# An attention and routing pipeline with three engines' orders rearranged and filler matmuls added

## Chip, cores and metric

One core of one Trainium2 chip. The metric is the time of one launch in device microseconds; the number given for a kernel is the median of its runs.

## What is computed

A transformer block over 512 sequences of 32 tokens and 128 channels, with a mixture of experts (8 experts, 2 for each token). Cut to what matters:

```
h = layer_norm(x, ln1);  q, k, v = h @ Wq, h @ Wk, h @ Wv          # 4 heads of 32
wei = softmax(causal(q @ k^T * scale));  x = x + (wei @ v) @ Wo + bo
nx = layer_norm(x, ln2)
noisy = nx @ Wr + br + noise * softplus(nx @ Wn + bn)
top 2 of noisy -> softmax over the two;  skip where sigmoid(nx @ Wsk + bsk) > 0.5
out = x + sum over the two experts: gate * (relu(nx @ W1[e] + b1[e]) @ W2[e] + b2[e])
```

## The kernel before, in words

The 16384 tokens are cut into 32 tiles of 512 (`NG` = 32; each is `J` = 4 groups of 128 rows). The first stage (about 14 to 480 us of the span) takes all tiles through attention and routing and scatters each tile's normalised rows, once for each chosen expert, into a table in DRAM. The second stage (about 480 to 720 us) runs the experts over blocks of 512 rows of that table, and the third combines the results. The change touches only the first stage.

The first stage is a software pipeline written out by hand. Every engine runs `step(t, par)` for t = -2 to 34 (`pipeline`, L360); t = 5 to 28 are in a hardware loop of two steps for each turn, the others are written out. In step t an engine works on parts of several tiles: t + 2 (first norm), t + 1 (q, k, v), t (scores and softmax), t - 1 (attention output and its projection), t - 2 (second norm, logits) and t - 3 (top two, row numbers, scatter). Each engine executes its instructions in the order in which they are written in its `step`, and waits at each for the semaphores named ahead of it. All order is therefore that of the text; nothing else plans it.

What each engine does in a step t, with its lines:

- **VectorE** (`step`, L811): adds the projection to the residual, `xres`, L819 (tile t - 2); statistics L830 and their aggregation L835 (tiles t - 2 and t + 2 together), `var_eps` L839; four operations of routing that need the logarithm `nlog` (L844 to L853, tile t - 3); with ScalarE's `rstd0` the Newton step for 1/sqrt, L856 to L861, and `shift` L864; maximum of the scores L870 and `sc_m` L873 (tile t), which read the scores out of PSUM; top two and one-hot rows L879 to L898 (tile t - 3, `hot_any` L898); row sums of the softmax L902, reciprocal L911, `pn` L922 and the transpose `pT` L935 (tile t), with row numbers `rowno` L906, `fill` L915, `rowhot` L917 and `rows_of` L929 (tile t - 3) between them.
- **ScalarE** (`step`, L679): three activations on the noise logits L692 to L696 (t - 3); `hT` L701 (t + 1); logarithm and exponential of the variance L706, L708; `z1` L675 as four activations (t + 2); copy `qT` L718 (t + 1); `probs` L723 (t); copy `kT` L727 (t + 1); `z2` L675, four more (t - 2); `oT` L737 (t - 1); `nT` L743 (t - 2); `v_sb` L749 (t + 1); `pay` L754 (t - 2), which waits until the scatter that read this half of `pay` has landed.
- **TensorE** (`step`, L507): transposes of `z1` L504 (t + 1), which wait for L819 of the same step because they write the same PSUM bank; mask L521 and scores L527 (t), 128 matmuls of 32x32; q L535 and k L538 (t + 1); attention output L547 (t - 1), 128 matmuls of 32x32, which wait for `sc_m` of step t; ranks L558 to L562 (t - 3), which wait for `hot_any`; v L569 (t + 1); transposes of `z2` L504 (t - 2); bias and projection L581, L585 (t - 1), which wait for `oT`; logits L592, L596 (t - 2).
- **GpSimd** (`step`, L1122): two small operations L1128, L1130 and eight indirect DMAs L1135 (t - 3), after `rows_of`.
- **SyncE** loads x two tiles ahead and writes zeros into the result table.

In eight of the steps (t = -2 to 1 and 29 to 32, `splits`, L382) ScalarE and VectorE also cut one expert's weights in two parts (L761, L941), and ScalarE issues four DMAs for it at the start of the next step (L685, L669, L670).

ROUTE = 14 is the number of increments of `s_route` for each tile: 10 is reached with `hot_any`, 14 with `rows_of`. NORM = 7 is that of `s_norm`.

Of the kernel before, what the change touches and what calls it, by code (L numbers as in the profile page):

```python
# [17 lines left out]
ALU = mybir.AluOpType  # L18
# [18 lines left out]
def build(nc, x, noise, ln1_w, ln1_b, ln2_w, ln2_b, Wq, Wk, Wv, Wo, bo, Wr, br, Wn, bn, Wsk, bsk,  # L37
# [32 lines left out]
    with ctx:  # L70
# [10 lines left out]
        zeros = sb("zeros", [P, P])  # L81
        causal = sb("causal", [P, T])
# [418 lines left out]
        def _(pe):  # L501
# [4 lines left out]

            def step(t, par):  # L507
# [8 lines left out]
                if live(n):  # L516
                    apart(pe, (s_k_copied, n + 1),
                              (s_oT_made, n - 1),
                              (s_s_less, n))
                    for h in range(H):  # L520
                        nc.tensor.matmul(ps[:, h, 0:P], ident16[:], mask16[:].rearrange("p j t -> p (j t)"),  # L521
                                         start=True, stop=False)
                    for j in range(J):
                        for b in range(NB):
                            for h in range(H):
                                at = slice(j * P + b * T, j * P + (b + 1) * T)
                                m = nc.tensor.matmul(ps[b * T:(b + 1) * T, h, j * T:(j + 1) * T],  # L527
                                                     qT[h * HS:(h + 1) * HS, at], kT[h * HS:(h + 1) * HS, at],
                                                     start=False, stop=(j == J - 1),
                                                     tile_position=(h * HS, b * T))  # L530
                    m.then_inc(s_s_made, 1)
# [21 lines left out]
                if live(n):  # L553
                    pe.wait_ge(s_route, n * ROUTE + 10)
                    wait(pe, s_route, n * ROUTE)
                    for j in range(J):
                        rank = ps[:, 7, 384 + j * E1:384 + (j + 1) * E1]
                        nc.tensor.matmul(rank, before[:], hot_any[:, j, :], start=True, stop=(j == 0))  # L558
                        for i in range(j):
                            nc.tensor.matmul(rank, ones[:], hot_any[:, i, :], start=False, stop=(i == j - 1))  # L560
                    for j in range(J):
                        m = nc.tensor.matmul(ps[:, 7, 384 + J * E1:384 + (J + 1) * E1], ones[:], hot_any[:, j, :],  # L562
                                             start=(j == 0), stop=(j == J - 1))
                    m.then_inc(s_rank_made, 1)
                n = t + 1
# [6 lines left out]
                n = t - 2  # L572
                if live(n):
                    pe.wait_ge(s_z2, n + 1)
                    wait(pe, s_k_copied, upto(n + 4))
                    transposes(ps[:, 6, :], z2[:, par], s_z2T_made)
# [12 lines left out]
                if live(n):  # L589
                    pe.wait_ge(s_nT_made, n + 1)  # L590
                    wait(pe, s_route, n * ROUTE - 2)
# [73 lines left out]
        def _(act):  # L665
# [13 lines left out]
            def step(t, par):  # L679
                odd = 1 - par  # L680
                if splits(t - 1) is not None:
# [4 lines left out]
                    if e + 1 < E:  # L686
                        load_raw(e + 1)
                n = t - 3
# [14 lines left out]
                which = slice(0 if live(t + 2) else 1, 2 if live(t - 2) else 1)  # L703
                if live(t + 2) or live(t - 2):
                    act.wait_ge(s_norm, (t + 2) * NORM + 3)
                    nc.scalar.activation(log_var[:, which], var_eps[:, which], ACT.Ln).then_inc(s_norm_log, 1)  # L706
                    act.wait_ge(s_norm_log, t + 3)
                    nc.scalar.activation(rstd0[:, which], log_var[:, which], ACT.Exp, scale=-0.5).then_inc(s_norm_r0, 1)  # L708
# [6 lines left out]
                if live(n):  # L715
                    act.wait_ge(s_q_made, n + 1)
                    wait(act, s_s_made, n)
                    nc.scalar.activation(qT[:], ps[:, 4, :], ACT.Copy).then_inc(s_q_copied, 1)  # L718
                n = t
# [4 lines left out]
                n = t + 1  # L724
                if live(n):
                    act.wait_ge(s_k_made, n + 1)
                    nc.scalar.activation(kT[:], ps[:, 6, :], ACT.Copy).then_inc(s_k_copied, 1)  # L727
                n = t - 2
                if live(n):
                    act.wait_ge(s_norm, (t + 3) * NORM)  # L730
                    wait(act, s_z2T_made, n - 1)
                    norm_rows(z2[:, par], 1, n).then_inc(s_z2, 1)
# [75 lines left out]
        def _(dve):  # L808
            ev = nc.vector

            def step(t, par):  # L811
# [28 lines left out]
                n = t - 3  # L840
                if live(n):
                    logit = ps[:, 7, 0:J * LW].rearrange("p (j l) -> p j l", j=J)
                    dve.wait_ge(s_noise_log, n + 1)
                    ev.tensor_scalar(keep[:, bass.ds(n * J, J)], logit[:, :, 2 * E], 0.0, None,  # L844
                                     ALU.is_le).then_inc(s_route, 1)
                    if isinstance(n, int) and n == 0:
                        dve.wait_ge(s_noise_in, 16)
                    ev.scalar_tensor_tensor(spl[:], logit[:, :, E:2 * E], 0.0, nlog[:], ALU.max,
                                            ALU.add).then_inc(s_route, 1)
                    dve.wait_ge(s_route, n * ROUTE + 2)  # L850
                    ev.tensor_tensor(nsp[:], spl[:], tiles(noise_sb, n), ALU.mult).then_inc(s_route, 1)
                    dve.wait_ge(s_route, n * ROUTE + 3)
                    ev.tensor_tensor(noisy[:], nsp[:], logit[:, :, 0:E], ALU.add).then_inc(s_route, 1)  # L853
# [22 lines left out]
                if live(n):  # L876
                    apart(dve, (s_route, n * ROUTE + 4))
# [22 lines left out]
                if live(n):  # L900
                    dve.wait_ge(s_exp_made, n + 1)
                    ev.tensor_reduce(psum_row[:], probs[:], AX.X, ALU.add).then_inc(s_p_sum, 1)  # L902
                n = t - 3
# [4 lines left out]
                n = t  # L908
                if live(n):
                    dve.wait_ge(s_p_sum, n + 1)  # L910
                    ev.reciprocal(prec[:], psum_row[:]).then_inc(s_p_inv, 1)  # L911
                n = t - 3
                if live(n):
                    dve.wait_ge(s_route, n * ROUTE + 11)
                    ev.tensor_tensor(fill[:], fill[:], ps[:, 7, 384 + J * E1:384 + (J + 1) * E1],  # L915
                                     ALU.add).then_inc(s_route, 1)
                    ev.tensor_tensor(rowhot[:], hot[:], rowno[:].unsqueeze(1).to_broadcast([P, K, J, E1]),  # L917
                                     ALU.mult).then_inc(s_route, 1)
                n = t
                if live(n):  # L920
                    dve.wait_ge(s_p_inv, n + 1)
                    ev.tensor_tensor(pn[:], probs[:], prec[:].unsqueeze(3).to_broadcast([P, H, J, T]),  # L922
                                     ALU.mult).then_inc(s_p_norm, 1)
                n = t - 3
                if live(n):
                    dve.wait_ge(s_route, n * ROUTE + 13)
# [152 lines left out]
        def _(pool):  # L1079
# [9 lines left out]
            g.memset(one[:], 1.0)  # L1089
            g.memset(zeros[:], 0.0).then_inc(s_zeros_set, 1)  # L1090
# [92 lines left out]
```

## Time and profile before

| | us |
|---|---|
| runs | 814.46, 813.21, 808.23 (median 813.21) |
| the profiled execution's own time | 814.46 |
| its span | 812.5 |
| busy in the span: TensorE matmul, weight load | 579.6, 455.5 |
| VectorE, ScalarE, GpSimd | 576.5, 486.9, 413.0 |

The span is the time between first and last instruction of the profiled execution; its own time is that of the whole launch. Busy is the sum of the instructions of an engine, without its waits. No engine is busy for more than 71% of the span.

### The profile page before, as it was taken

Reading aid. Unit: us, or ns where it says so; the run is one execution under the profiler, and the core shown is the slowest. Engines: PE = TensorE matmul, PEld = TensorE weight load, DVE = VectorE, ACT = ScalarE, POOL = GpSimd, SP = SyncE. Lnnn points to the kernel's source line nnn. Section 1 sums busy time; section 2 is a strip of 40 time slices with the busy share of each in tenths; the row PEclk is TensorE's granted clock in tenths of the full one; section 3 lists DMA queues with packets and bytes.
Section 4 is the critical chain, followed back from the end, with each engine's and each line's share of the span. In section 5 each row is a group of like instructions: output and inputs, shape, how many; then the busy total and the mean of one; then the engine's idle time right before and its main releaser. Section 6 shows DMA issues by size and latency. Waiting matters only on the chain.

```text
span 812.5 us, 31537 instructions
## 1 busy us (share of the span) xinstructions
PE 579.6 (71%) x11012; PEld 455.5 (56%) x11012; DVE 576.5 (71%) x2270; ACT 486.9 (60%) x979; POOL 413.0 (51%) x478
## 2 busy tenths in 40 slices
PE   0466989989998998998865209999999999700000
PEld 0245767767776776777645207777777777500000
DVE  3366767887878788787664626777777777537887
ACT  2447666877877788687654208888888888400000
POOL 3000656677766777666655741666666666430000
PEclk9989989999999999999976559999999999855555
DMA  9764222332332332235443257777776777159997
GB/s 95 233 193 122 62 84 76 96 101 59 98 96 59 98 98 85 75 100 112 121 142 96 97 186 258 235 230 235 234 237 235 238 234 238 49 143 292 301 301 223
DMA packets 164172, 127.32 MB, mean 157 GB/s; under 512 B 38050, under 2 KB 142595, under 8 KB 164128
## 3 DMA queue, kind: packets, MB, share of 16 engines
q1 hardware_dynamic: 127264, 90.00, 37.8%
q10 hardware_dynamic: 24576, 20.98, 8.6%
q0 software_dynamic: 12288, 15.77, 6.1%
q8 instruction: 27, 0.44, 0.2%
q14 instruction: 17, 0.14, 0.1%
HBM read 73.86 MB, written 62.78 MB: 168 GB/s over the span
## 4 chain that ended last, share of the span: by engine, by line
PE 41%; DVE 22%; issue 14%; DMA 7%; ACT 5%; POOL 4%; DVEq 3%; ACTq 2%; SPq 1%; POOLq 0%
PE ps L547 6%; PE ps L504 6%; DMA out<-z 5%; DVE stats L830 4%; PE ps L569 4%; POOL expert_rows L1135 3%; PE ps L637 3%; PE ps L585 3%; PE ps L638 3%; PE ps L639 3%; PE ps L625 3%; PE ps L627 3%; PE ps L626 3%; DVE sc_m L873 2%; DVE smax L870 2%
## 5 line engine op out<-in xcount | busy, mean ns | idle before, releaser
L1135 POOL DMA_INDIRECT expert_rows<-pay,rows_of x256 | 254.2, 993 | 195.0 <-DVE rows_of L929 116.1
L1147 POOL DMA_INDIRECT expert_results<-z,words x128 | 135.1, 1055 | 106.9 <-DVE z L1028 75.6
L675 ACT ACTIVATE z<-xres,shift,rstd 128x128 f32 (+1 forms) x256 | 105.1, 483 | 34.4 <-DVE shift L864 34.4
L1042 DVE TENSOR_TENSOR hlo<-h,hhi 128x512 fp32r<-128x512 f32 x128 | 89.7, 701 | 45.7 <-ACT hhi L788 43.6
L786 ACT ACTIVATE h<-ps,w1x 128x512 f32<-128x512 f32 x128 | 88.3, 690 | 34.8 <-PE ps L627 31.3
L788 ACT ACTIVATE hhi<-ps,w1x 128x512 fp32r<-128x512 f32 x128 | 87.3, 682 | 0.0
L547 PEld LDWEIGHTS ps<-pT,v_sb 32*32 32x32 f32 x4096 | 48.4, 106 | 66.0 <-issue 64.6
L547 PE MATMUL ps<-pT,v_sb 32*32 32x32 f32 x4096 | 58.0, 204 | 35.7 <-DVE sc_m L873 25.2
L504 PE MATMUL ps<-ident,z 128*128 128x128 f32 x256 | 46.3, 310 | 25.8 <-ACT z L675 20.0
L637 PE MATMUL ps<-hhi,w2x 128*128 128x512 f32 x128 | 57.3, 447 | 4.2 <-issue 4.2
L527 PE MATMUL ps<-kT,qT 32*32 32x32 f32 x4096 | 55.8, 201 | 3.9
L527 PEld LDWEIGHTS ps<-kT,qT 32*32 32x32 f32 x4096 | 45.8, 103 | 13.7 <-issue 8.1
L625 PE MATMUL ps<-xhi,w1x 128*128 128x512 f32 x128 | 51.7, 404 | 2.2 <-DVE xlo L1017 2.1
L535 PE MATMUL ps<-hT,wq 128*128 128x512 f32 x64 | 39.7, 705 | 18.6 <-ACT hT L701 18.5
L830 DVE BATCH_NORM_STATS2 stats<-xres 128x6 f32 (+1 forms) x256 | 52.7, 278 | 0.2
L638 PE MATMUL ps<-hhi,w2x 128*128 128x512 f32 x128 | 51.6, 403 | 0.0
L639 PE MATMUL ps<-hlo,w2x 128*128 128x512 f32 x128 | 51.2, 400 | 0.0
L626 PE MATMUL ps<-xlo,w1x 128*128 128x512 f32 x128 | 51.0, 399 | 0.0
L627 PE MATMUL ps<-xhi,w1x 128*128 128x512 f32 x128 | 51.0, 398 | 0.0
L504 PEld LDWEIGHTS ps<-ident,z 128*128 128x128 f32 x256 | 32.4, 158 | 30.8 <-issue 26.0
L819 DVE TENSOR_TENSOR xres<-ps,xres 128x512 f32 (+1 forms) x32 | 22.1, 690 | 35.8 <-PE ps L585 34.7
L569 PE MATMUL ps<-wv,hT 128*128 128x128 f32 x256 | 43.3, 322 | 0.0
(147 smaller groups left out, 1321.5 us busy)
## 6 DMA issues: line engine op xcount, KB each, us to landing
w1x<-split_weights SPq DMA_DIRECT2D x33, 514.0 KB, 3.7
w2x<-split_weights SPq DMA_DIRECT2D x33, 512.5 KB
expert_results<-zeros SPq DMA_DIRECT2D x32, 512.0 KB
pay<-expert_rows SPq DMA_DIRECT2D x33, 264.0 KB, 3.6
xres<-in_r_x SPq DMA_DIRECT2D x32, 256.0 KB
split_weights<-w2x ACTq DMA_DIRECT2D x16, 512.0 KB
hhi<-expert_results SPq DMA_DIRECT2D x32, 256.0 KB, 3.7
hlo<-expert_results SPq DMA_DIRECT2D x32, 256.0 KB, 3.8
```

Of the source, the lines that this page charges most:

```text
L504: m = nc.tensor.transpose(to[:, j * P:(j + 1) * P], of[:, j], ident[:])
L527: m = nc.tensor.matmul(ps[b * T:(b + 1) * T, h, j * T:(j + 1) * T], qT[h * HS:(h + 1) * HS, at], kT[h * HS:(h + 1) * HS, at], start=False, ...
L547: m = nc.tensor.matmul(ps[h * HS:(h + 1) * HS, b, P + j * T:P + (j + 1) * T], v_sb[b * T:(b + 1) * T, odd, j, h * HS:(h + 1) * HS], pT[b * ...
L625: nc.tensor.matmul(ps[:, c, :], w_hi, xhi[:, par], start=True, stop=False)
L637: nc.tensor.matmul(ps[:, bank, :], w_hi, hhi[:, c], start=(c == 0), stop=False)
L675: m = nc.scalar.activation(z[:, j:j + 1], tile(xres, n, j), ACT.Identity, bias=shift[:, which, j:j + 1], scale=rstd[:, which, j:j + 1])
L786: nc.scalar.activation(h32[:, c % 2], ps[:, c, :], ACT.Relu, bias=b1_c).then_inc(s_h32_made, 1)
L788: nc.scalar.activation(hhi[:, c], ps[:, c, :], ACT.Relu, bias=b1_c).then_inc(s_h_hi, 1)
L830: m = ev.bn_stats(stats[:, w, j:j + 1], tile(xres, n, j))
L1042: ev.tensor_tensor(hlo[:, c], h32[:, c % 2], hhi[:, c].bitcast(F32), ALU.subtract).then_inc(s_h_lo, 1)
L1135: g.indirect_dma_start(rows, bass.IndirectOffsetOnAxis(ap=rows_of[:, odd, k * J + j:k * J + j + 1], axis=0), pay[:, odd, k, j, :], None, b ...
L1147: g.indirect_dma_start(results, bass.IndirectOffsetOnAxis(ap=words[:, slot, j:j + 1], axis=0), yrow[slot][:, j, :], None, bounds_check=K * ...
```

## The change

- **ScalarE**: the logarithm and exponential of the variance (L706, L708) move ahead of the three noise activations and of `hT`. `z2` moves from behind `kT` to ahead of `z1`. The copy `kT` moves ahead of `probs`.
- **VectorE**: the four routing operations L844 to L853 move from ahead of the Newton step to behind `sc_m`. The softmax operations L911 and L922 run right behind L902; `rowno`, `rowhot`, `fill`, `rows_of` follow all three; `rowhot` now comes ahead of `fill`. L935 stays last.
- **TensorE**: eight filler matmuls (bf16, 128x128 by 256 columns, into columns that nothing reads) ahead of the mask and scores in every step that has scores; the transposes of `z2` move ahead of v; the logits wait for all 14 increments of the previous tile's routing instead of 12.
- **GpSimd**: one more memset in the set-up (`filler`).

The core of the diff (wait lines of moved parts move with them):

```diff
+            def keep_clock(times):
+                for _ in range(times):
+                    nc.tensor.matmul(ps[:, 0, 2 * P:4 * P], ones[:], filler[:], start=True, stop=True)
...
                               (s_s_less, n))
+                    keep_clock(8)
                     for h in range(H):
...
                     m.then_inc(s_rank_made, 1)
+                n = t - 2
+                if live(n):
+                    pe.wait_ge(s_z2, n + 1)
+                    wait(pe, s_k_copied, upto(n + 4))
+                    transposes(ps[:, 6, :], z2[:, par], s_z2T_made)
                 n = t + 1
...
                     pe.wait_ge(s_nT_made, n + 1)
-                    wait(pe, s_route, n * ROUTE - 2)
+                    wait(pe, s_route, n * ROUTE)
...
+                which = slice(0 if live(t + 2) else 1, 2 if live(t - 2) else 1)
+                if live(t + 2) or live(t - 2):
+                    act.wait_ge(s_norm, (t + 2) * NORM + 3)
+                    nc.scalar.activation(log_var[:, which], var_eps[:, which], ACT.Ln).then_inc(s_norm_log, 1)
+                    act.wait_ge(s_norm_log, t + 3)
+                    nc.scalar.activation(rstd0[:, which], log_var[:, which], ACT.Exp, scale=-0.5).then_inc(s_norm_r0, 1)
                 n = t - 3
                 if live(n):
                     act.wait_ge(s_logits_made, n + 1)
...
+                n = t - 2
+                if live(n):
+                    act.wait_ge(s_norm, (t + 3) * NORM)
+                    wait(act, s_z2T_made, n - 1)
+                    norm_rows(z2[:, par], 1, n).then_inc(s_z2, 1)
                 n = t + 2
...
                     nc.scalar.activation(qT[:], ps[:, 4, :], ACT.Copy).then_inc(s_q_copied, 1)
+                    act.wait_ge(s_k_made, n + 1)
+                    nc.scalar.activation(kT[:], ps[:, 6, :], ACT.Copy).then_inc(s_k_copied, 1)
                 n = t
...
                     ev.tensor_reduce(psum_row[:], probs[:], AX.X, ALU.add).then_inc(s_p_sum, 1)
-                n = t - 3
-                if live(n):
-                    dve.wait_ge(s_rank_made, n + 1)
...
-                n = t
-                if live(n):
                     dve.wait_ge(s_p_sum, n + 1)
                     ev.reciprocal(prec[:], psum_row[:]).then_inc(s_p_inv, 1)
```

## Rows read from the trace of the kernel before

**Rows 1.** The page's line of TensorE's granted clock, in tenths, in 40 slices

```profile
PEclk9989989999999999999976559999999999855555
```

**Rows 2.** Timeline of VectorE, `xres` L819: start us, us, engine, line, tiles, [idle before]

```profile
70.17 0.69 DVE L819 TENSOR_TENSOR xres<-ps,xres 128x512 f32<-128x512 f32 x1 [1.82 <-PE ps L585]
...
184.83 0.69 DVE L819 TENSOR_TENSOR xres<-ps,xres 128x512 f32 x1 [1.96 <-PE ps L585]
...
219.42 0.69 DVE L819 TENSOR_TENSOR xres<-ps,xres 128x512 f32 x1 [0.79 <-PE ps L585]
...
389.28 0.69 DVE L819 TENSOR_TENSOR xres<-ps,xres 128x512 f32<-128x512 f32 x1 [2.29 <-PE ps L585]
```

**Rows 3.** The timeline, ScalarE, one step

```profile
233.42 0.20 ACT L692 ACTIVATE nabs<-ps 128x32 f32<-128x32 f32 x1 [0.53 <-PE ps L596]
...
234.14 0.76 ACT L701 ACTIVATE hT<-ps,norm 128x512 f32<-128x512 f32 x1
...
235.84 0.21 ACT L706 ACTIVATE log_var<-var_eps 128x8 f32<-128x8 f32 x1 [0.95 <-DVE var_eps L839]
...
236.08 0.21 ACT L708 ACTIVATE rstd<-log_var 128x8 f32<-128x8 f32 x1
...
237.40 1.65 ACT L675 ACTIVATE z<-xres,shift,rstd 128x128 f32 x4 [1.11 <-DVE shift L864]
...
241.97 0.58 ACT L737 ACTIVATE oT<-ps 128x512 f32<-128x512 f32 x1
```

**Rows 4.** The timeline, VectorE, the same step

```profile
232.62 0.69 DVE L819 TENSOR_TENSOR xres<-ps,xres 128x512 f32 x1 [1.99 <-PE ps L585]
...
241.65 0.23 DVE L917 TENSOR_TENSOR rowhot<-hot,rowno 128x72 f32<-128x72 f32 x1
...
241.80 0.68 DVE L922 TENSOR_TENSOR pn<-probs,prec 128x512 f32<-128x512 f32 x1
...
242.40 0.22 DVE L929 TENSOR_REDUCE rows_of<-rowhot 128x8 uint32<-128x72 f32 x1
...
242.54 0.70 DVE L935 STREAM_TRANSPOSE pT<-pn 128x512 f32<-128x512 f32 x1
...
244.06 0.69 DVE L819 TENSOR_TENSOR xres<-ps,xres 128x512 f32 x1 [0.83 <-PE ps L585]
```

**Rows 5.** The timeline, VectorE, a step that has no routing yet

```profile
41.52 0.69 DVE L902 TENSOR_REDUCE psum_row<-probs 128x16 f32<-128x512 f32 x1 [1.39 <-ACT probs L723]
...
42.53 0.69 DVE L922 TENSOR_TENSOR pn<-probs,prec 128x512 f32<-128x512 f32 x1
```

**Rows 6.** The timeline, TensorE matmuls, the same step as rows 3

```profile
233.87 0.39 PE L521 MATMUL ps<-mask,ident 128*128 128x128 bf16 x4
...
236.97 1.02 PE L538 MATMUL ps<-hT,wk 128*128 128x512 f32 x2
...
238.74 2.12 PE L547 MATMUL ps<-pT,v_sb 32*32 32x32 f32 x128 [0.74 <-DVE sc_m L873]
...
240.81 0.19 PE L558 MATMUL ps<-hot_any,before 128*128 128x9 bf16 x2
...
241.16 1.14 PE L569 MATMUL ps<-wv,hT 128*128 128x128 f32 x8
...
242.14 0.64 PE L504 MATMUL ps<-ident,z 128*128 128x128 f32 x4
...
242.61 0.38 PE L581 MATMUL ps<-bias,ones 128*128 128x512 bf16 x1
...
242.83 1.05 PE L585 MATMUL ps<-wo,oT 128*128 128x128 f32 x8
```

**Rows 7.** The timeline, GpSimd, first scatter of two steps in a row

```profile
268.56 1.07 POOL L1135 DMA_INDIRECT expert_rows<-pay,rows_of  x1 [0.66 <-issue]
...
279.84 1.07 POOL L1135 DMA_INDIRECT expert_rows<-pay,rows_of  x1 [0.67 <-issue]
```

**Rows 8.** Windows: busy of PE, PEld, DVE, ACT, POOL; granted clock; DMA share; GB/s

```profile
228.00:232.00 4.00, 4.00 (x27) 3.85 (x24) 1.90 (x7) 2.68 (x7) 2.80 (x4) 0.57 0.61 178
```

More of the change, by code:

```diff
@@ L81, in build @@
         zeros = sb("zeros", [P, P])
+        filler = sb("filler", [P, 2 * P], BF16)
         causal = sb("causal", [P, T])
@@ L702, in step @@
                                          scale=norm1[:, 0:1]).then_inc(s_hT_made, 1)
[L703 to L708, printed above, removed]
+                n = t - 2
[3 more added lines that the diff above has]
+                    norm_rows(z2[:, par], 1, n).then_inc(s_z2, 1)
                 n = t + 2
@@ L839, in step @@
                     ev.tensor_scalar(var_eps[:, which], moments[:, which, :, 1], EPS, None, ALU.add).then_inc(s_norm, 1)
-                n = t - 3
[L841 to L853, printed above, removed]
                 if norms:
@@ L876, in step @@
                 if live(n):
+                    logit = ps[:, 7, 0:J * LW].rearrange("p (j l) -> p j l", j=J)
+                    dve.wait_ge(s_noise_log, n + 1)
+                    ev.tensor_scalar(keep[:, bass.ds(n * J, J)], logit[:, :, 2 * E], 0.0, None,
+                                     ALU.is_le).then_inc(s_route, 1)
+                    if isinstance(n, int) and n == 0:
+                        dve.wait_ge(s_noise_in, 16)
+                    ev.scalar_tensor_tensor(spl[:], logit[:, :, E:2 * E], 0.0, nlog[:], ALU.max,
+                                            ALU.add).then_inc(s_route, 1)
+                    dve.wait_ge(s_route, n * ROUTE + 2)
+                    ev.tensor_tensor(nsp[:], spl[:], tiles(noise_sb, n), ALU.mult).then_inc(s_route, 1)
+                    dve.wait_ge(s_route, n * ROUTE + 3)
+                    ev.tensor_tensor(noisy[:], nsp[:], logit[:, :, 0:E], ALU.add).then_inc(s_route, 1)
                     apart(dve, (s_route, n * ROUTE + 4))
@@ L902, in step @@
                     ev.tensor_reduce(psum_row[:], probs[:], AX.X, ALU.add).then_inc(s_p_sum, 1)
+                    dve.wait_ge(s_p_sum, n + 1)
+                    ev.reciprocal(prec[:], psum_row[:]).then_inc(s_p_inv, 1)
+                    dve.wait_ge(s_p_inv, n + 1)
+                    ev.tensor_tensor(pn[:], probs[:], prec[:].unsqueeze(3).to_broadcast([P, H, J, T]),
+                                     ALU.mult).then_inc(s_p_norm, 1)
                 n = t - 3
@@ L907, in step @@
                                      fill[:].unsqueeze(1).to_broadcast([P, J, E1]), ALU.add).then_inc(s_route, 1)
-                n = t
[L909 to L913, printed above, removed]
                     dve.wait_ge(s_route, n * ROUTE + 11)
+                    ev.tensor_tensor(rowhot[:], hot[:], rowno[:].unsqueeze(1).to_broadcast([P, K, J, E1]),
+                                     ALU.mult).then_inc(s_route, 1)
                     ev.tensor_tensor(fill[:], fill[:], ps[:, 7, 384 + J * E1:384 + (J + 1) * E1],
                                      ALU.add).then_inc(s_route, 1)
[L917 to L926, printed above, removed]
+                    dve.wait_ge(s_route, n * ROUTE + 12)
                     wait(dve, sent[odd], pair(n, odd, SENT))
@@ L1089, in _ @@
             g.memset(one[:], 1.0)
+            g.memset(filler[:], 1.0)
             g.memset(zeros[:], 0.0).then_inc(s_zeros_set, 1)
```

12 lines of the change are left out of this document (removed).

## The prediction

> **What bounds the kernel now.** I read the page first: no engine is busy for more than 71% of the span, so the first stage, where each engine runs its written order, is bound by a ring through several engines, not by one of them. GpSimd comes near: from the first scatter of one tile to that of the next it needs 11.28 us even where `rows_of` has long been there [rows 7]. Then the starts of `xres` L819, one for each step, give the pace: 184.83 to 219.42 is three steps, 34.59 us or 11.53 each [rows 2]; the next takes 13.20 (219.42 to 232.62) [rows 2, 4]. In it the granted clock was 0.57 from 228 to 232, so for the most part at 1.2 of 2.4 GHz [rows 8]. Such short steps of 13.1 to 13.4 us come seven times, mostly every fourth step. From step 3 to step 29, 70.17 to 389.28, there are 26 steps in 319.11 us; at 11.53 they would take 299.8, so 19.3 us are lost: seven times 1.67 = 11.7, and the rest in two longer losses early in the loop, one of them in the slice from 102 to 122 us, where the page's clock line has an 8 [rows 1, 2].
>
> Which ring sets the 11.53? I followed one step with the timeline, from L819 at 232.62. ScalarE gets the variance and starts L706 at 235.84, 3.22 later; it had stood idle for 0.95 for it, so VectorE came last [rows 3, 4]. L706 to the first z1 is 1.56, with 1.11 idle for `shift`; z1, qT, probs, kT and z2 then run without a gap until `oT` starts at 241.97, 4.57 later; `oT` takes 0.58 [rows 3]. The bias matmul starts 0.06 behind it, and the projection ends at 243.88, 1.27 later; the next L819 starts 0.18 after that [rows 4, 6]. The sum is 3.22 + 1.56 + 4.57 + 0.58 + 0.06 + 1.27 + 0.18 = 11.44, which is exactly the distance of the two L819. So ScalarE's part of 6.7 us is on the ring. The three noise activations and `hT` are not: they lie before 235.84, in the time in which VectorE works out the variance. TensorE's 0.74 before L547 [rows 6] and VectorE's 0.83 before L819 [rows 4] are slack of the others, though small.
>
> **The change, part by part.** *ScalarE, L706 and L708 first.* ScalarE is in order, and now it stands at L706 until 3.22 after L819, as before, but with the noise activations and `hT` behind it. Their cover is gone: they run after L708 and are on the path. From L692 to `hT` is 0.72, `hT` takes 0.76 [rows 3]. In return the wait of 1.11 for `shift` goes, as the Newton step runs beside them. L706 to the start of the eight norm activations becomes 0.24 + 0.21 + 0.72 + 0.76 less 0.10 of overlap = 1.83, against 1.56.
>
> *z2, z1, qT, kT ahead of probs.* The five together still take 4.57, as these are the same instructions; but probs is now the last, and ends 0.10 behind the start of what follows, thus at 3.22 + 1.83 + 4.57 + 0.10 = 9.72 after L819. Before, only z1 and qT stood ahead of it. `sc_m` is ready long before.
>
> *VectorE.* Everything of the softmax waits for probs, and VectorE is in order with the next L819 behind it. L902 to L922 takes 1.01 where nothing is between [rows 5]. Behind L922 come `rowno`, `rowhot`, `fill`, `rows_of` and then the transpose: 0.60 from L922 to the next start, then 0.23 for `rowno` and 0.26 for `rowhot` (both priced by the 0.23 of L917, the second with 0.03 of handover to `rows_of`); 0.14 from `rows_of` to L935; and 0.70 less 0.07 of overlap until L819 can start [rows 4]. That is 1.01 + 0.60 + 0.49 + 0.14 + 0.63 = 2.87. So the new ring is 9.72 + 0.04 handover + 2.87 = 12.63 us: L819, variance, L706, noise, hT, z2, z1, q, k, probs, softmax, row numbers, transpose, next L819. The four routing operations L844 to L853 move out of the wait for L708, where they cost nothing, to behind `sc_m`, where VectorE has over 2 us free until probs: nothing either way.
>
> *TensorE.* Now q waits for the late `hT`, and k, attention output, ranks, transposes of z2, v and projection follow without a gap. From L819: 3.22 + 1.93 (L706 to the end of hT) + 0.10 + 1.94 (q and k at 1.02 less overlap) + 2.07 (L547) + 0.35 (ranks) + 0.98 (v) + 0.47 (z2) + 1.27 + 0.18 = 12.5 [rows 3, 6]. This second ring is just shorter than 12.63, so neither can be relieved alone. The moved transposes change only the order in this sum.
>
> *Fillers.* The trace has no such matmul. Four of 128 columns take 0.39 in all [rows 6]; eight of twice the columns are at most 1.56, and at least 0 if they only fill a hole. I take 0.9, nearer to the streaming pace of the 512 columns of L581 (0.38, so 0.19 for 256, less what overlaps). They lie between the transposes of z1 and the mask, which starts 1.25 after L819 [rows 4, 6]. With them the scores end at 1.25 + 0.9 + 0.39 + 2.07 (as L547) = 4.6, while `hT` ends at 3.22 + 1.93 = 5.15: hidden up to 0.5 above my value. VectorE's maximum of the scores could start at about the same 4.6, and has 1 us of slack before anything of it is late. What hides the fillers is the wait for `hT`; without it their 0.9 would be on TensorE's ring. The memset lies in the set-up, beside the first loads.
>
> *Waits.* The logits wait for `rows_of`, ready at about 12.0; TensorE gets there at about 12.3, so 0 now, 0.3 of slack. Behind them stand only the transposes of the next z1, which wait for L819 anyway. `pay` and SyncE's loads have over a microsecond to spare, and GpSimd's 11.28 [rows 7] lies under 12.63.
>
> *Sum.* The old ring by the same method is 11.44 where the mean is 11.53, so I add the same 0.09: 12.72, or 1.19 more, times 26 steps = +30.9. In the steps that are written out hT comes 0.45 later behind L706 and L708 (0.24 + 0.21) [rows 3]: five of them, +2.3, and +0.5 for the later `rows_of` that starts the last scatters; +2.8. The fillers against the clock: the clock fell right behind the stretch in which TensorE idles 0.74 and then runs 2.07 of small matmuls and ranks [rows 6]. With k now directly ahead of L547 that idle time is gone, and full matmuls of the fillers stand ahead of the scores. I take it that the seven short losses go: -11.7. In sum +22.0. The profiled execution's own time is 814.46, so 836.5; it lies 1.25 above the median 813.21, so I forecast 835.2, or 835.
>
> What stands against that gain: the Trainium skill, page "TensorE: Matmul & The Clock Gate", Part 4: PE-mode transpose, says that transposes do not count as busy for the clock gate. By that rule the z2 transposes, moved in behind the ranks, would make the weak stretch longer than it looks, and the clock would still fall. The row shows them at full pace (0.64 for four) [rows 6] and cannot show what the gate makes of them; the result is the first rival.
>
> **Rivals.** *A, the clock falls as before.* 2.07 + 0.35 + 0.47 of small matmuls and transposes follow each other, and the dip of rows 8 came in a step like its neighbours, so I can't exclude it. Then -11.7 is lost; what a dip costs falls from 1.67 to 1.37, as TensorE's ring has 0.2 of slack. +30.9 + 2.8 - 2.1 = +31.6: 845.
>
> *B, faster: the clock is worth more than the order costs.* If the fillers hold the full clock in every step, all 19.3 us come back [rows 1, 2]. The ring's price decides: under 0.74 us a step (19.3 / 26) the kernel is faster. The ring has about seven handovers from one engine to another; if each costs 0.07 less than in the row I took, the growth is 0.65, 17 us. Beside it, the wait of about 1 us for `shift` [rows 3] could also go in the eight steps with weight cutting, where the variance is ready early: -8. That gives 17 - 19.3 - 8 = -10: 803. For it speaks that two rings of equal length are each only as good as the rows; against it, that every handover is in the sum as measured.
>
> *C, no change that can be told.* The same, with the ring at 0.9 more and no gain in the cutting steps: 23.4 + 2.8 - 19.3 = +7: 820. *D, a new wait:* fillers at the upper price or at half clock push the scores 0.7 later, and with the logits waiting for `rows_of` the ring grows by some 0.5 a step: +13 on A or on the forecast: 848 to 858.
>
> **Chances.** Forecast 0.44, A 0.30, D 0.05, C 0.13, B 0.08. One per cent, 8 us, is about what a measurement of this kernel can tell from no change. Slower by over 1% is forecast, A and D, 0.79; within it C, 0.13; faster B, 0.08. The range leaves out B, most of D and a part of C: 818 to 851.
>
> **What would show it.** In the new profile L819 should come every 12.7 us in the loop. ScalarE's idle time before L706 should grow from 0.95 to some 3 us and become its longest wait, and that before z1 vanish; VectorE should wait for probs before L902 and hardly for the projection before L819; TensorE should wait for `hT` before q by about 1 us and not for `sc_m`. GpSimd should idle over 1 us a step. The experts' stage should be the same. The forecast is wrong if L819 comes at 11.6 or less, if ScalarE's wait before L706 stays under 1.5 us, or if the growth is not in the first stage; its clock term is wrong if the seven dips are still there.

## The result and the profile after

The changed kernel takes 836.4 us (median of 4, 834.1 to 838.1) against 812.5 (median of 4, 808.2 to 814.5): ratio 1.030, interval 1.025 to 1.035. The forecast was slower, 835 us. The profiled execution took 838.76 us (forecast 836.5) with a span of 836.8 us; that is 24.3 more than the span of before.

The lines of the changed kernel are numbered anew. In the rows below: `xres` is L825 (before L819), L706 and L708 of before are L699 and L701, the noise activations L706 to L710, `hT` L715, z2 and z1 L683, `probs` L738, `pay` L760; VectorE's maximum L862, row sums L906, `rowno` L915, `rowhot` L918, `rows_of` L925, transpose L931; TensorE's fillers L512, scores L535, q L543, attention output L555, transposes L505, v L582, projection L593.

First the clock line of the page, which answers to [rows 1]:

```profile
PEclk9987999999999999999988656999999999965555
```

Then the starts of `xres`, for step 3, two neighbours in the loop, and step 29, as in [rows 2]:

```profile
76.53 0.69 DVE L825 TENSOR_TENSOR xres<-ps,xres 128x512 f32<-128x512 f32 x1 [1.96 <-PE ps L593]
...
244.96 0.65 DVE L825 TENSOR_TENSOR xres<-ps,xres 128x512 f32 x1
...
257.54 0.69 DVE L825 TENSOR_TENSOR xres<-ps,xres 128x512 f32 x1
...
408.72 0.65 DVE L825 TENSOR_TENSOR xres<-ps,xres 128x512 f32<-128x512 f32 x1
```

From 244.96 to 257.54 is 12.58 us, where the kernel before took 11.53. Of the 26 steps from step 3 to step 29, 22 take 12.57 to 12.70 us, and the seven losses of every fourth step are not there; the four early ones take 12.4 to 15.0 (12.44, 14.90, 12.75, 14.97).

ScalarE in that step, from the timeline (as [rows 3]):

```profile
245.65 1.06 ACT L760 ACTIVATE pay<-z 128x1024 f32<-128x1024 f32 x1 [1.55 <-DMA expert_rows<-pay,rows_of]
248.16 0.21 ACT L699 ACTIVATE log_var<-var_eps 128x8 f32<-128x8 f32 x1 [1.45 <-DVE var_eps L845]
...
248.51 0.18 ACT L706 ACTIVATE nabs<-ps 128x32 f32<-128x32 f32 x1
...
249.22 0.76 ACT L715 ACTIVATE hT<-ps,norm 128x512 f32<-128x512 f32 x1
249.88 3.17 ACT L683 ACTIVATE z<-xres,shift,rstd 128x128 f32 x8
...
253.91 0.62 ACT L738 ACTIVATE probs<-sc_m 128x512 f32<-128x512 f32 x1
```

L699 comes 3.20 after L825. Behind it, without a gap, stand the noise activations and `hT`, and z2 and z1 start 1.72 after L699; there is no wait for `shift` any more. `probs` is the last of the five and ends at 254.53, 9.57 after L825 (forecast 9.72).

VectorE (as [rows 4]):

```profile
249.96 0.69 DVE L862 TENSOR_REDUCE smax<-ps 128x16 f32<-128x512 f32 x1 [0.55 <-PE ps L535]
...
254.56 0.69 DVE L906 TENSOR_REDUCE psum_row<-probs 128x16 f32<-128x512 f32 x1 [0.53 <-ACT probs L738]
...
255.57 0.69 DVE L910 TENSOR_TENSOR pn<-probs,prec 128x512 f32<-128x512 f32 x1
256.18 0.19 DVE L915 TENSOR_TENSOR rowno<-ps,fill 128x36 f32<-128x36 f32 x1
256.40 0.23 DVE L918 TENSOR_TENSOR rowhot<-hot,rowno 128x72 f32<-128x72 f32 x1
...
256.77 0.23 DVE L925 TENSOR_REDUCE rows_of<-rowhot 128x8 uint32<-128x72 f32 x1
256.91 0.70 DVE L931 STREAM_TRANSPOSE pT<-pn 128x512 f32<-128x512 f32 x1
```

L906 had waited 0.53 for `probs`; from there to the next L825 at 257.54 it never stops: 2.98 us (forecast 2.87). L825 follows the transpose without any wait for the projection, where before it had waited in nearly every step. This is the ring of the forecast: 3.20 + 1.72 + 4.65 + 0.03 + 2.98 = 12.58.

TensorE (as [rows 6]):

```profile
246.18 1.04 PE L512 MATMUL ps<-filler,ones 128*128 128x256 bf16 x8
...
247.37 1.90 PE L535 MATMUL ps<-kT,qT 32*32 32x32 f32 x128
250.03 1.12 PE L543 MATMUL ps<-hT,wq 128*128 128x512 f32 x2 [0.76 <-ACT hT L715]
...
251.94 2.08 PE L555 MATMUL ps<-pT,v_sb 32*32 32x32 f32 x128
...
254.46 0.64 PE L505 MATMUL ps<-ident,z 128*128 128x128 f32 x4
254.93 1.06 PE L582 MATMUL ps<-wv,hT 128*128 128x128 f32 x8
...
256.04 1.05 PE L593 MATMUL ps<-wo,oT 128*128 128x128 f32 x8
```

The fillers start every 0.11 us, and the mask behind the eight at 247.05: 0.87 in all. q waits 0.76 for `hT`, and L555 follows k without the 0.74 us of idle time of before. The projection ends at 257.09, 0.45 ahead of L825.

The waits of the loop (from 60 to 410 us), with the sum in us, the count and the longest of each:

```profile
ACT log_var L699 <- DVE var_eps L845: 53.2, 27, 4.3
...
ACT pay L760 <- DMA expert_rows<-pay,rows_of: 30.7, 22, 1.8
...
PE ps L543 <- ACT hT L715: 16.1, 26, 1.4
...
DVE psum_row L906 <- ACT probs L738: 19.2, 27, 3.4
...
DVE xres L825 <- PE ps L593: 6.7, 3, 2.4
```

`xres` waits three times for the projection instead of 25 times. ScalarE's idle time before L699 is only 1.4 to 1.8 us in most steps of the loop, not the 3 us named beforehand. In this step it is 1.45, just under the 1.5 at which the prediction had called itself wrong. The sign was badly chosen, for a reason that I had missed: `pay` now waits 1.55 for the last scatter of two tiles before. The two waits together are the 3 us; the one of `pay` costs nothing, as L699 is not ready before. The other signs are there: GpSimd waits 1.48 for `rows_of` in this step, and the part behind the first stage grew by 1.4 us only.

Where the 24.3 us come from, by the starts of `xres` and the last scatter (ends at 478.3 before and 501.2 after). The undisturbed pace is that of a step without a stall and without a fall of the clock:

| | before | after | difference |
|---|---|---|---|
| start to step 3 | 70.2 | 76.5 | +6.4 |
| 26 steps at the undisturbed pace | 26 x 11.53 | 26 x 12.60 | +27.8 |
| what the 26 steps lose beside it | 19.3 | 4.6 | -14.7 |
| step 29 to the last scatter | 89.0 | 92.5 | +3.5 |
| the rest | 334.2 | 335.6 | +1.4 |

The third line of the table is not the clock alone. The two long steps of the kernel before (15.15 us from step 3, 15.77 from step 5) each hold a stall of TensorE in the middle of the 128 matmuls of the attention output, and the two long ones of the changed kernel (14.90 and 14.97, steps 4 and 6) each hold one too, of 1.14 and 1.69 us. In brackets is the idle time ahead of an instruction, and `issue` means that it waited for no semaphore that the profile shows. TensorE, before:

```profile
79.65 0.42 PE L547 MATMUL ps<-pT,v_sb 32*32 32x32 f32 x31 [2.59 <-issue]
...
105.92 0.40 PE L547 MATMUL ps<-pT,v_sb 32*32 32x32 f32 x24 [1.60 <-issue]
```

And after:

```profile
126.80 0.35 PE L555 MATMUL ps<-pT,v_sb 32*32 32x32 f32 x13 [1.69 <-issue]
```

Behind each stall the granted clock is low: 0.50 from 80 to 84 and from 108 to 112 us before, 0.64 from 100 to 104 and 0.72 from 128 to 132 after. So these steps lose by a stall and by the clock together. From step 7 to step 29 the clock of the changed kernel never falls.

### The profile page after: what moved, and what is told of

It is laid out like the page before. It is cut to its first block, busy times and chain, and to the rows that moved or that the text cites. A ratio compares the mean times of both kernels' runs of the same rounds, so it can differ in the third digit from the quotient of the medians.

```text
span 836.8 us, 32038 instructions
## 1 busy us (share of the span) xinstructions
PE 600.3 (72%) x11268; PEld 469.4 (56%) x11268; DVE 591.1 (71%) x2270; ACT 487.7 (58%) x979; POOL 421.5 (50%) x479
## 3 DMA queue, kind: packets, MB, share of 16 engines
q0 software_dynamic: 12288, 15.77, 5.8%
## 4 chain that ended last, share of the span: by engine, by line
PE 30%; DVE 19%; ACT 18%; issue 16%; DMA 7%; ACTq 3%; DVEq 3%; POOL 2%; SPq 1%; POOLq 0%
ACT z L683 7%; DMA out<-z 5%; PE ps L505 5%; DVE stats L836 5%; PE ps L633 3%; PE ps L634 3%; PE ps L635 3%; PE ps L645 3%; PE ps L646 3%; PE ps L647 3%; DVE moments L841 2%; DVE psum_row L906 2%; POOL expert_rows L1132 2%; ACT probs L738 2%; PE ps L543 2%
## 5 line engine op out<-in xcount | busy, mean ns | idle before, releaser
L683 ACT ACTIVATE z<-xres,shift,rstd 128x128 f32 (+1 forms) x256 | 102.0, 481 | 1.8 <-DVE shift L856 1.4
L555 PEld LDWEIGHTS ps<-pT,v_sb 32*32 32x32 f32 x4096 | 47.1, 106 | 45.6 <-issue 44.6
L555 PE MATMUL ps<-pT,v_sb 32*32 32x32 f32 x4096 | 56.9, 205 | 14.3 <-issue 5.3
L535 PE MATMUL ps<-kT,qT 32*32 32x32 f32 x4096 | 59.7, 202 | 8.7 <-issue 4.6
L699 ACT ACTIVATE log_var<-var_eps 128x8 f32<-128x8 f32 (+1 forms) x36 | 7.5, 208 | 99.2 <-DVE var_eps L845 80.4
L543 PE MATMUL ps<-hT,wq 128*128 128x512 f32 x64 | 40.5, 718 | 30.9 <-ACT hT L715 30.9
L505 PE MATMUL ps<-ident,z 128*128 128x128 f32 x256 | 43.8, 297 | 26.2 <-ACT z L683 19.2
L535 PEld LDWEIGHTS ps<-kT,qT 32*32 32x32 f32 x4096 | 47.8, 104 | 20.2 <-issue 14.1
L760 ACT ACTIVATE pay<-z 128x1024 f32<-128x1024 f32 x32 | 33.8, 1055 | 33.1 <-DMA expert_rows<-pay,rows_of 33.1
L505 PEld LDWEIGHTS ps<-ident,z 128*128 128x128 f32 x256 | 29.1, 149 | 30.3 <-issue 29.9
```

Source lines behind the costliest of these rows:

```text
L505: m = nc.tensor.transpose(to[:, j * P:(j + 1) * P], of[:, j], ident[:])
L555: m = nc.tensor.matmul(ps[h * HS:(h + 1) * HS, b, P + j * T:P + (j + 1) * T], v_sb[b * T:(b + 1) * T, odd, j, h * HS:(h + 1) * HS], pT[b * ...
L683: m = nc.scalar.activation(z[:, j:j + 1], tile(xres, n, j), ACT.Identity, bias=shift[:, which, j:j + 1], scale=rstd[:, which, j:j + 1])
```

## Experiments

The theory: the growth is the ring that the new orders make (order theory), and the fillers cost no time but hold the clock. The first rival: the fillers are what costs. Each run is compared with runs of the kernel before on the same chip: 815.5 us for runs 1 to 4, 809.9 for runs 5 to 8 and 814.0 for runs 9 to 12. Ratios can be compared with each other, times of different groups only roughly; "26 steps" are those from the `xres` of step 3 to that of step 29 in the profile.

### 1. The kernel before with the fillers

```diff
+                    keep_clock(8)
                     for h in range(H):
```

> The kernel before with one part of the change, the eight fillers. Order theory: the growth comes from the rearranged orders, and the fillers cost nothing, since they end before anything waits for TensorE (0.7 us of slack ahead of L547). They hold the granted clock, so the seven short dips and part of the two long ones go: steps of 11.5 to 11.7 us, 797 us (793 to 803), 0.98 of before. Filler theory (they are what the change costs): 0.9 us of every step's path, about 835 us. If they neither cost nor hold the clock: 812.

Measured: 817.5 us, ratio 1.003, interval 1.000 to 1.007. Neither theory's number. Yet the 26 steps took 309.5 us instead of 319.1, none over 12 us after two early ones: the fillers cost no 0.9 a step and kept the clock. The gain was lost at the edges: step 3 started 5.9 us later, and the four steps from step 29 on took 5.3 more. Step 2 took 17.6 us instead of 12.0. TensorE's timeline there:

```profile
59.69 1.88 PE L510 MATMUL ps<-filler,ones 128*128 128x256 bf16 x8
...
61.92 1.43 PE L533 MATMUL ps<-kT,qT 32*32 32x32 f32 x122
65.25 0.26 PE L533 MATMUL ps<-kT,qT 32*32 32x32 f32 x6 [1.91 <-issue]
...
68.09 1.44 PE L553 MATMUL ps<-pT,v_sb 32*32 32x32 f32 x117
71.90 0.28 PE L553 MATMUL ps<-pT,v_sb 32*32 32x32 f32 x11 [2.37 <-issue]
```

Twice TensorE stops in the middle of 128 matmuls (1.91 and 2.37 us). On the other hand the kernel before had its stall of 2.59 us one step later, and this run has none there: step 3 took 11.0 us instead of 15.15. So a part of the loss in step 2 and of the gain in the 26 steps looks like one stall in another place. The fillers themselves take 0.21 us each here, twice what they take in the loop, so they run at 1.2 GHz for the most part (granted clock 0.61 from 60 to 64 us).

### 2. The kernel after without the fillers

```diff
-                    keep_clock(8)
                     for h in range(H):
```

> The kernel after with the fillers taken out. Order theory: the ring through ScalarE and VectorE does not hold them, so the undisturbed step stays at 12.60 us. If the rearranged order alone keeps the clock up: 836 us. If the fillers do it, short dips are back, each costing 1.4 us at most as TensorE's ring has little slack: 838 to 848 us. Filler theory (they are what the change costs): about 813 us.

Measured: 847.8 us, ratio to before 1.040 (1.031 to 1.049), so some 11 us slower than the full change. The fillers are not what it costs: they save part of it. Single steps do take 12.60 us, but most take 13.2 to 13.9, since the clock falls in nearly all of them. The page's clock line, and a window with busy times, granted clock and DMA:

```profile
PEclk9878898989888888989977756999999999855555
```

```profile
212.00:216.00 4.00, 4.00 (x51) 1.53 (x51) 2.80 (x21) 3.79 (x10) 3.09 (x4) 0.59 0.08 24
224.00:228.00 4.00, 2.47 (x3) 1.17 (x4) 3.32 (x21) 3.94 (x12) 3.09 (x4) 0.69 0.08 23
```

In the first TensorE is busy for all 4 us and gets 0.59; in the second it is busy 2.47 of 4, in one long wait for `hT`. Without fillers the new order is worse for the clock than the old one (0.84 over the span against 0.865).

### 3. The kernel before with ScalarE's new order

The edit: ScalarE's part of the diff alone.

> The kernel before with ScalarE's new order alone. VectorE still has the four routing operations ahead of the Newton step, and these now wait for noise logarithms that ScalarE makes behind L706 and L708. Order theory: shift comes about 1.1 us later than in the full change, so the ring is 6.15 to the norm activations + 4.57 + 0.14 + 2.4 of VectorE = 13.3 us a step: 26 times 1.8 more, about 860 us (850 to 868). Rival (VectorE's or TensorE's order is the cause, ScalarE's is harmless): 812 us.

Measured: 860.4 us, ratio 1.055 (1.045 to 1.064), undisturbed steps of 13.35 us. The rows (VectorE's L817 is `xres`, L842 the first routing operation; ScalarE's L675 z2 and z1):

```profile
240.85 0.69 DVE L817 TENSOR_TENSOR xres<-ps,xres 128x512 f32 x1
...
244.08 0.21 ACT L691 ACTIVATE log_var<-var_eps 128x8 f32<-128x8 f32 x1 [2.26 <-DVE var_eps L837]
...
245.38 0.16 DVE L842 TENSOR_SCALAR keep<-ps 128x4 f32 x1 [1.34 <-ACT nlog L702]
...
247.09 3.19 ACT L675 ACTIVATE z<-xres,shift,rstd 128x128 f32 x8 [1.20 <-DVE shift L862]
...
251.14 0.62 ACT L730 ACTIVATE probs<-sc_m 128x512 f32<-128x512 f32 x1
...
254.20 0.65 DVE L817 TENSOR_TENSOR xres<-ps,xres 128x512 f32 x1
```

`shift` comes behind four operations that wait for the noise logarithm, and z2 starts 6.24 after L817 (expected 6.15). So ScalarE's order alone is enough for the growth and more. VectorE's move of L844 to L853, which was rated at nothing, belongs with it: without that move the step is 0.75 longer than the 12.60 of the full change.

### 4. The kernel after with ScalarE's old order

> The kernel after with ScalarE's old order. Order theory: probs is early again and VectorE's tail waits for nothing from ScalarE; what is left is TensorE, where the transposes of z2 wait for z2 and v comes behind them, ahead of the projection: L819 + 9.5 (z2) + 0.5 + 0.9 (v) + 1.3 (projection) + 0.2 = 12.3 to 12.4 us a step; with the fillers holding the clock about 822 us (815 to 830). Rival (ScalarE's order is the whole cost): steps of 11.5 us, 797 us. Rival (it is not the cause): 836 us.

Measured: 852.0 us, ratio 1.047 (1.037 to 1.057): above all the ranges. The pace was right where the clock was up, 12.16 to 12.4 us, but eleven of the 26 take 13.7 to 14.1, besides two early ones of 15.0 and 15.5. So ScalarE's order is not the whole cost either: with the old one and fillers the kernel before takes 11.7 us a step (run 5 below), and the new orders of VectorE and TensorE still add some 0.5. TensorE (L566 ranks, L505 transposes, L582 v):

```profile
226.98 2.04 PE L555 MATMUL ps<-pT,v_sb 32*32 32x32 f32 x128
229.34 0.21 PE L566 MATMUL ps<-hot_any,before 128*128 128x9 bf16 x2 [0.32 <-DVE hot_any L904]
...
230.07 0.66 PE L505 MATMUL ps<-ident,z 128*128 128x128 f32 x4 [0.22 <-ACT z L683]
230.57 1.78 PE L582 MATMUL ps<-wv,hT 128*128 128x128 f32 x8
```

After L555 TensorE waits 0.32 for `hot_any`, which VectorE's new order makes late, then 0.22 for z2, which together are about the 0.5; v then takes 1.78 instead of 1.06, at the low level. Each such drop delays the projection, on which the ring now runs. With fillers in every step, the clock still fell. VectorE's order and TensorE's order were not tried each by itself on the kernel before.

### 5 and 6. Fillers in the hardware loop only

```diff
-                    keep_clock(8)
+                    if not isinstance(t, int):
+                        keep_clock(8)
```

On the kernel before:

> The kernel before with the fillers in the hardware loop only (t = 5 to 28). In the first run with fillers the 26 steps took 309.5 us instead of 319.1, but step 2 took 17.6 instead of 12.0 and the steps after 29 took 64.5 instead of 59.2, with stalls of TensorE that the profile ascribes to issue. Theory: the fillers in the written-out steps cause these stalls; without them there the edges are as before and the gain of 9.6 stays: 803 us (799 to 807), 0.988. Rival: the edge cost has another cause or moves elsewhere: 812 to 817 us.

On the kernel after:

> The kernel after with the fillers in the hardware loop only. Step 2 took 16.5 us with fillers and 12.0 without, the steps from 29 took 62.7 and 58.5. Theory of the edges: 836.4 - 8.6 = 828 us (824 to 832), loop steps of 12.60. Rival: 836.

Measured: 803.0 us, ratio 0.991 (0.988 to 0.994), and 827.9 us, ratio 1.022 (1.016 to 1.028). Both totals are as expected. Step 2 is back at 11.8 and 12.0 us. The parts of run 5 are not quite those named: in its profile the 26 steps take 303.9 us, 15.2 less than before and not 9.6, as they hold no stall and the clock does not fall in them. So of the change's growth 6 to 8 us (8.5 between the medians, which are not of one group, 6.3 by the ratios, whose intervals overlap; 8.6 in step 2 and from step 29 on in the profiles) were fillers in the written-out steps, where TensorE stalls at issue: in step 2 of the changed kernel 2.45 us in the scores and 1.32 in the attention output. On the kernel before, fillers in the loop are a gain of about 1%.

### 7. The kernel after with L706 and L708 back behind hT

> The kernel after with L706 and L708 alone back behind hT. Order theory: hT is off the path again, and the wait for shift is on it: probs ends at 3.22 + 1.56 + 4.57 + 0.10 = 9.45 after L819, and with 0.04 + 2.87 of VectorE the undisturbed step is 12.36 us, 0.24 less than after; with the clock held 836.4 - 6 - 2 = 828 us. If the old place alone carried the cost: 11.5 us a step, 808 us. The run with ScalarE's whole old order had many steps at the low clock (13.8 us); if TensorE's order with an early q does that here too: 845 to 852 us.

Measured: 842.8 us, ratio 1.040 (1.033 to 1.046): not 828, just under the range for early q and a falling clock, and 6.4 more than after. The undisturbed step is 12.3 to 12.5 (expected 12.36), so the ring is as worked out, but the clock is down again in seven of the later steps (13.6 to 14.1 us), as in run 4. The waits that both share and the full change has less of (3.3 us in 12 waits and 4.7 in 2, from 80 to 380 us), here those of run 7:

```profile
PE ps L566 <- DVE hot_any L902: 13.7, 21, 1.3
...
DVE xres L825 <- PE ps L593: 13.3, 8, 3.5
```

With an early q, TensorE finishes L555 before `hot_any` is there (0.65 on average in 21 steps). In the full change the late `hT` delays L555 until `hot_any` is nearly or quite there. It looks as if the order returned in clock a part of what it costs in pace; but the wait stands in 21 steps and the clock fell in seven, so this is not shown.

### 8. An order with shorter rings

```diff
 ScalarE, from shift on:  z1, qT, probs, kT, z2, oT, nT, v_sb, pay
+ScalarE, from shift on:  z2, qT, probs, kT, oT, z1, nT, v_sb, pay
-TensorE:  q, k, L547, ranks, v, z2 transposes, projection
+TensorE:  q, k, v, L547, ranks, z2 transposes, projection
```

> A new order on the kernel before: ScalarE makes z2 first and z1 behind oT, TensorE runs v ahead of L547, in the 0.74 us where it stood idle; fillers in the loop only. Ring theory: ScalarE's part up to oT loses the 1.55 of z1, TensorE's part from sc_m to the projection loses 0.95 of v and gains 0.2, so both rings fall to 10.8 to 11.0 us and GpSimd's 11.28 sets the step: 26 times 0.25 less than the run with fillers in the loop, 796 us (793 to 801) if the clock holds. Rival: TensorE idles longer in a step and the clock falls more often, each time 1.7 us: 800 to 812 us. If the rings are not what bounds it: as the run with fillers in the loop.

Measured: 825.2 us, ratio 1.019 (1.013 to 1.025). The ring theory's number failed by 29 us, and its rivals' too, with a clock that never fell in the loop: steps of 12.3 to 12.5. Against run 5 the 26 steps take 17.0 us more, and step 3 starts 5.5 us later. I had worked out two rings and left a third out. TensorE, and VectorE's maximum:

```profile
245.85 1.05 PE L592 MATMUL ps<-wo,oT 128*128 128x128 f32 x8
...
247.84 0.33 PE L599 MATMUL ps<-bias,ones 128*128 128x384 bf16 x1 [0.94 <-ACT nT L750]
...
248.87 0.60 PE L505 MATMUL ps<-ident,z 128*128 128x128 f32 x4
...
250.50 1.94 PE L534 MATMUL ps<-kT,qT 32*32 32x32 f32 x128
...
252.52 0.69 DVE L877 TENSOR_REDUCE smax<-ps 128x16 f32<-128x512 f32 x1 [0.70 <-PE ps L534]
...
255.17 1.83 PE L561 MATMUL ps<-pT,v_sb 32*32 32x32 f32 x128
```

The logits (L599) wait 0.94 for `nT`, which stands behind z1 on ScalarE; the next z1 transposes, fillers and scores are late, VectorE's maximum L877 waits 0.70, and `sc_m` and L561 follow.

### 9. The kernel after with TensorE's old order

> The kernel after with TensorE's old order (v ahead of the transposes of z2), fillers as in the change. Ring theory: the sum over TensorE's part is the same in either order, and VectorE's ring of 12.6 is the longer one: steps of 12.60 us and 836 us (832 to 840). Rival (the early transposes are part of the cost): 12.1 us or less a step, 824 us. For the rule on transposes and the clock: if they weakened the stretch behind L555, it makes no difference here, as the clock fell nowhere in the loop of after.

Measured: 838.9 us, ratio 1.031 (1.026 to 1.036), loop steps of 12.60 us. The place of the z2 transposes makes no difference here, neither to the pace nor to the clock. (The expectation has the clock fall nowhere in the loop of after; it does once, in step 6, behind the stall of 1.69 us, and it does so here too.)

### 10 and 11. The shorter rings mended

z1 now stands behind `nT`; without fillers:

> The order with shorter rings again, mended: z1 stands behind nT instead of ahead of it, so that the logits no longer wait for nT (0.95 us a step in the last run) and the scores no longer come late; no fillers. Ring theory: TensorE's part ends at 10.7 after L819, TensorE's own work is 10.6 a step, GpSimd's 11.28 sets the pace: loop steps of 11.3 to 11.5 us; 803 to 808 us with the clock falling as in before. Rival (z1 so late holds up its transposes): steps over 12 us, 820 us or more.

With four in the loop:

> The same with four fillers in the loop instead of none. TensorE's work is 0.45 more, 11.05 a step, still under GpSimd's 11.28. If four hold the clock: 795 us (791 to 800). If they don't: as the run without.

Measured: 809.3 us, ratio 0.994 (0.991 to 0.996), and 813.7 us, ratio 0.999 (0.996 to 1.002), against 814.0. The first is just above its range. Without fillers nearly every loop step takes 11.3 to 11.45 us, as expected, against 11.53, and no regular drop of the clock is left, so fillers are not the only way to be rid of it. The 26 steps take 306.7 us, 12.4 less than before. Most of that is eaten by the start (step 3 begins at 76.5 us instead of 70.2) and by the written-out steps from 29 on (62.2 us against 59.2); a step of 15.56 is in the 26. Four fillers did not make it better but some 4 us slower; in their trace steps of 11.3 alternate with steps of up to 12.0. Why, was not followed up.

### 12. The kernel before with four fillers in the loop

> The kernel before with four fillers in the loop instead of eight. With eight the median step was 11.72 us, with the old order and no fillers 11.53: eight make TensorE the tightest engine (10.6 us of work and 0.9 of fillers are 11.5). Four cost 0.45 less: steps of 11.55 and 799 us if the clock is held, 803 to 806 if it falls again at times.

Measured: 802.5 us, ratio 0.987 (0.982 to 0.992). The median step is 11.59, 0.12 less than with eight, but the clock falls again at times (one window at 0.57):

```profile
256.00:260.00 4.00, 4.00 (x22) 3.84 (x22) 1.91 (x7) 2.65 (x6) 3.05 (x5) 0.57 0.67 200
```

Its interval and that of run 5 overlap, so which is better stays open. Both beat the kernel before, by 0.9 and 1.3%, and the kernel after by more.

| run | us | ratio to before | undisturbed step |
|---|---|---|---|
| after | 836.4 | 1.030 | 12.60 |
| 1 before, fillers | 817.5 | 1.003 | 11.45 to 11.8 |
| 2 after, none | 847.8 | 1.040 | 12.60 |
| 3 before, ScalarE new | 860.4 | 1.055 | 13.35 |
| 4 after, ScalarE old | 852.0 | 1.047 | 12.2 to 12.4 |
| 5 before, fillers in the loop | 803.0 | 0.991 | 11.5 to 11.8 |
| 6 after, fillers in the loop | 827.9 | 1.022 | 12.59 |
| 7 after, L706 back | 842.8 | 1.040 | 12.3 to 12.5 |
| 8 shorter rings | 825.2 | 1.019 | 12.3 to 12.5 |
| 9 after, TensorE old | 838.9 | 1.031 | 12.60 |
| 10 rings mended | 809.3 | 0.994 | 11.4 |
| 11 the same, four fillers | 813.7 | 0.999 | 11.2 to 12.0 |
| 12 before, four fillers in the loop | 802.5 | 0.987 | 11.5 to 11.7 |

## Why the prediction held, and where it did not

- **The ring.** Worked out at 12.63, with the 0.09 by which the mean of before lay over its own sum at 12.72; measured 12.60. The term was +30.9 and came out at +27.8: the 0.09 was not needed. Its parts stand in the rows one by one, and run 3 hit the step of another order (13.35 for 13.3). That the old ring's terms gave 11.44, "exactly the distance of the two L819", was no check of it: the terms are differences of starts that follow each other, and add up to that distance by themselves. The check is that each part had the wait of the next behind it.
- **The second ring, TensorE's, 12.5.** The projection ends 12.13 after L825, with its handover of 0.18 thus 12.3 rather than 12.5; mis-sized by 0.2, without effect. It does show in run 4: with ScalarE's old order `xres` waits for the projection in every step, and the step is 12.2 to 12.4 us and not 11.5. (In run 7 the step of 12.3 to 12.5 is still the first ring's.)
- **The fillers' own cost.** 0.9 each step, hidden: measured 0.87. In the loop that held. VectorE's maximum of the scores started 5.00 after L825 and not 4.6, behind a wait of 0.55, which the slack named ahead covered.
- **The clock term.** -11.7 for the seven short losses: all seven are gone. With what the longer ones gave 14.7 came back; but the two long losses of before, 7.6 us in all, were not the clock alone, as rival B took them: 2.59 and 1.60 of them are stalls. Run 2 shows that the fillers are needed for it in the new order, runs 1 and 5 that they suffice on the old one. But the reason given, that the idle time ahead of L547 goes with the new order, was only half of it: without fillers the new order had the clock down in nearly every step. And fillers are not enough by themselves, as runs 4 and 7 show: there TensorE idles behind L555 instead, and the clock falls.
- **The edges.** This step failed. I gave them +2.8, 2.3 of it from the later `hT` and 0.5 from the later `rows_of`. They cost +9.9 (6.4 and 3.5). Run 6 puts most of it on the fillers in the written-out steps: without them step 3 starts at 72.3 and the four steps from step 29 on take 58.5 us, against 76.5 and 62.7. What is left at the start, 72.3 to 70.2, is about what the late `hT` was priced at. I had priced the fillers as time on TensorE alone, and had given the stalls at `issue`, which the trace of the kernel before already showed, no term at all.
- **Waits.** "`pay` has over a microsecond to spare" was wrong: it waits 1.55 for its scatter in the loop, off the path.
- **Rival A (the clock falls as before)** is out for this kernel. Run 9, which moves four transposes out of the stretch behind the ranks, changes nothing. The Trainium skill, page "TensorE: Matmul & The Clock Gate", Part 4: PE-mode transpose, says that transposes don't count as busy in the same way as other matmuls. No run here shows an effect of it. **Rivals B and C** fell with the ring: its step is 12.60 and not 12.2 or 12.4, as the handovers cost what the rows said. **D** fell as well; the later wait for `rows_of` delays nothing that is on the path.

That 835 came so near 836.4 is in part luck, as terms cancel. The ring was put 3.1 us too high and the gain in the 26 steps 3.0 too small, which both made the forecast too long; the edges were put 7.1 too low and the rest 1.4, which made it too short.

## To carry to other kernels

In a pipeline of in-order engines with no engine full, write down the ring with its rows, and ask of each moved instruction whether it stood in a wait that hid it; an activation put behind a wait instead of ahead of it goes onto the path whole. Write down all rings, also those over work that looks late and unimportant: run 8 was lost to the logits. Filler matmuls paid here in the hardware loop (0.99), where they held the clock, and cost in the steps that are written out; try the two apart. Before a lost microsecond is put down to the clock, look for a stall ahead of it.

## What was not expected of the hardware

- In steps whose code runs for the first time TensorE stops at times in the middle of a row of matmuls that wait for nothing, and where it stops goes by the count of its instructions. Count the records of TensorE in the trace (matmuls, weight loads and those of its sequencer) and list the stalls of over 0.65 us inside a row, up to the first turn of the hardware loop. In the five kernels with fillers in every step (after, runs 1, 4, 7 and 9) they are at 1218, 1473, 2754 and 4034 in each, 0.8 to 2.8 us long, though orders and times differ. In the kernel before, without any filler, they are at 1986 and 3266, in run 3 at 1986, in run 2 at 3010, in run 6 at 3266, in run 10 at 1729 and 3010, in run 11 at 3010. Taken together, these places lie 255 to 257 records apart or a multiple of that (1281 and 1280 are five times 256). In the further turns of the loop there is none. That fits instructions which are supplied in blocks of that size and come late when the code is new; the trace names only `issue`, so the reason is argued and not shown, and why some blocks stall and others not stays open (runs 5, 8 and 12 have none up to there).
- Eight fillers (16 more TensorE instructions) in the written-out steps cost 0.8% on the changed kernel (run 6 against it) and 1.2% on the kernel before (run 1 against run 5). In the hardware loop they cost some 0.2 us a step on the old order (median 11.72 in run 5, against 11.53 undisturbed) and nothing that can be told on the new one (12.59 in run 6, 12.60 in run 2).
- How often the clock falls does not follow from the sum of TensorE's idle time. With fillers and 0.76 ahead of q it did not fall from step 7 on; with 0.3 to 0.65 between L555 and the ranks, and fillers as well, it fell in seven and eleven of the later steps, and each drop cost 1.2 to 1.9 us. From 150 to 370 us TensorE idled 17.7 and 14.8 us in these two runs (7 and 4), but 22.7 in run 8, whose clock never fell there, and 16.3 in run 10, which has no fillers and one drop. It looks as if the place of the idle time counts; what exactly decides was not found.
